# Second attention: the scores of the next group issued between the second and the third transposed pair of heads

## The diff under test

`transposes` takes the pairs that it is to issue. In each slot the first two pairs now come straight behind `values(G - 1)`, then `scores(G + 1)`, then the last two pairs. No instruction is added or taken away, and the waits stay with the instructions that had them. Programs of the other engines are the same.

```diff
-                def transposes(G):
-                    for r in range(per_ch):
+                def transposes(G, pairs_of_group):
+                    for r in pairs_of_group:
                         n = per_ch * G + r
                         pe.wait_ge(p_done, n + 1)
                         if n >= 2:
...
                 for G in range(ALL):
                     if G:
                         values(G - 1)
+
+                    transposes(G, range(2))
                     if G + 1 < ALL:
                         scores(*divmod(G + 1, groups))
-                    transposes(G)
+                    transposes(G, range(2, per_ch))
                     ahead.tensor(pe, ("xa1", G), quarters_at(G))
```

## What the kernel has to compute

```python
HEADS, DIM_Q, DIM_KV, INNER = 16, 512, 512, 512        # 32 features per head
q = shape(H @ Wq, Lq) * dph ** (-0.5)                  # H: layer norm of x, 8 x 64 x 512
k = shape(T @ Wk, Lkv)                                 # T: the context, 8 x 512 x 512
v = shape(T @ Wv, Lkv)
scores = jnp.einsum('bhqd,bhkd->bhqk', q, k)
ext = (1.0 - mask.astype(scores.dtype))[:, None, None, :] * jnp.finfo(scores.dtype).min
attn = jax.nn.softmax((scores + ext).astype(jnp.float32), axis=-1)
out = jnp.einsum('bhqk,bhkd->bhqd', attn, v)
return out.transpose(0, 2, 1, 3).reshape(B, Lq, INNER) @ Wo
```

## Baseline

| | |
|---|---|
| median of 3 runs | 1126.43 us |
| the profiled execution's own time | 1128.84 us |
| its span, first to last instruction | 1127.0 us |
| mean granted TensorE clock | 0.992 of full speed |
| PE busy over the span | 1086.2 us (96%) |
| DVE, ACT busy over the span | 540.5 us (48%), 469.8 us (42%) |
| the second attention's slots | about 846 to 974 us of the span |

### Its profile

One profiled execution on the slowest core, in us unless ns is written; L12 is line 12 of the kernel. 1 busy time (PEld: TensorE's weight loads), 2 busy tenths in 40 slices (PEclk: granted clock), 3 DMA queues, 4 the chain that ended last, 5 costly groups with the idle time before them and its releaser, 6 DMA issues. The chain is left out here.

```text
span 1127.0 us, 18338 instructions
## 1 busy us (share of the span) xinstructions
PE 1086.2 (96%) x7376; PEld 834.6 (74%) x7382; DVE 540.5 (48%) x1144; ACT 469.8 (42%) x894; POOL 246.2 (22%) x237
## 2 busy tenths in 40 slices
PE   7999999999999999999999999899999999799988
PEld 5657777777777777778887888667657766578867
DVE  5112323222224554364537222576726578748875
ACT  4433333345554333351202222285436677526521
POOL 0003434100000000050462673195002000064400
PEclk9999999999999999999999999999999999999989
DMA  8125565532423433351622330734376455140031
GB/s 312 49 96 213 187 226 204 203 130 98 170 95 96 139 106 126 104 176 58 262 75 75 91 96 19 289 136 158 118 279 244 151 207 209 58 156 1 2 149 38
DMA packets 62597, 157.90 MB, mean 140 GB/s; under 512 B 5808, under 2 KB 15152, under 8 KB 56880
## 3 DMA queue, kind: packets, MB, share of 16 engines
q1 hardware_dynamic: 51424, 127.09, 32.2%
q10 hardware_dynamic: 11088, 29.63, 7.2%
HBM read 109.51 MB, written 47.19 MB: 139 GB/s over the span
## 5 line engine op out<-in xcount | busy, mean ns | idle before, releaser
L232 PE MATMUL bank<-ahead_ctx_hi,ahead_w_hi 128*128 128x512 f32 x384 | 157.5, 410 | 9.0 <-DVE ahead_w_lo L841 8.2
L232 PE MATMUL bank<-ahead_ctx_hi,ahead_w_lo 128*128 128x512 f32 x384 | 151.0, 393 | 0.0
L232 PE MATMUL bank<-ahead_ctx_lo,ahead_w_hi 128*128 128x512 f32 x384 | 150.7, 392 | 0.0
L887 DVE COPY xa_q_all<-bank 128x128 f32<-128x128 f32 x32 | 9.3, 291 | 206.6 <-PE bank L684 206.6
L232 PE MATMUL bank<-xa_wv_hi,ahead_ctx_hi 128*128 128x512 f32 x256 | 99.8, 390 | 0.0
L232 PE MATMUL bank<-xa_wv_lo,ahead_ctx_hi 128*128 128x512 f32 x256 | 99.6, 389 | 0.0
L232 PE MATMUL bank<-xa_wv_hi,ahead_ctx_lo 128*128 128x512 f32 x256 | 99.6, 389 | 0.0
L466 ACT ACTIVATE xa_v<-bank 128x512 f32<-128x512 f32 x64 | 38.2, 598 | 133.8 <-PE bank L232 133.7
L232 PEld LDWEIGHTS bank<-ahead_ctx_hi,ahead_w_hi 128*128 128x128 f32 x384 | 72.9, 190 | 25.7 <-DVE ahead_ctx_lo L443 8.1
L232 PEld LDWEIGHTS bank<-ahead_ctx_hi,ahead_w_lo 128*128 128x128 f32 x384 | 72.6, 189 | 15.7
L232 PEld LDWEIGHTS bank<-ahead_ctx_lo,ahead_w_hi 128*128 128x128 f32 x384 | 72.9, 190 | 14.1 <-issue 0.2
(11 more groups left out here) (295 smaller groups left out, 2328.0 us busy)
## 6 DMA issues: line engine op xcount, KB each, us to landing
ahead_staging<-in_ff_w SPq DMA_DIRECT2D x32, 512.0 KB, 4.6
ahead_kv_d<-ahead_staging ACTq DMA_DIRECT2D x64, 256.0 KB, 2.4
xa_kv<-ahead_kv_d SPq DMA_DIRECT2D x16, 1024.0 KB, 7.3
xa_ctx_raw<-in_ctxT SPq DMA_DIRECT2D x32, 256.0 KB, 3.4
tiles_d<-ahead_staging SPq DMA_DIRECT2D x16, 512.0 KB, 3.7
ahead_ctx_d<-ahead_ctx_hi SPq DMA_DIRECT2D x6, 1024.0 KB, 4.8
ahead_ctx_d<-ahead_ctx_lo SPq DMA_DIRECT2D x6, 1024.0 KB, 7.3
ahead_ctx_hi<-ahead_ctx_d ACTq DMA_DIRECT2D x6, 1024.0 KB, 6.4
```

Of the source, the lines that this page charges most:

```text
L232: last = pe.matmul(out, lhsT[i], rhs[j], start=start and n == 0, stop=stop and n == 2)
L887: dve.tensor_copy(q_all[:, 2 * g:2 * g + 2, S * b:S * b + S], core.bank[BO][:, 0:2 * S].rearrange("p (c s) -> p c s", c=2)).then_inc(o_don ...
```

## Forecast, written ahead of the run

PE was taken to set the pace, DVE not far behind. Slots 0 to 4 and the longer ring in slots 5 to 14 summed to +10.4 us on 1126.4: 1136.8 us, chance 0.70, own range 1134 to 1139, wider 1131 to 1140.5.

## Timing with the edit

The kernel now needs 1.2% more time.

The changed kernel took 1140.32 us (median of 4 runs, 1139.27 to 1146.73) beside 1126.73 us before (4 runs, 1126.14 to 1128.05): ratio 1.0118, 95% interval 1.0086 to 1.0149. Beside the last experiments it was timed again: 1143.41 beside 1128.63 us, ratio 1.0131 (1.0112 to 1.0150). By the medians it is 13 to 15 us slower; forecast were 10.4. The ratios in this text are those on record; they are not quotients of the medians beside them and differ from those by up to 0.002.

What follows compares the result with a forecast made beforehand.

Steps and rivals of the forecast that it cites:

- The hole goes: PE's gap before the third transpose pair, waiting for ACT to free bank 4, disappears: 0.57 us gained per slot with scores.
- The `o_done` wait is uncovered: First transposes wait for DVE's copy to free bank 4, no longer hidden by scores: 0.86 us in every slot from 1.
- The seam: Transposes followed directly by scores on PE: 0.03 us taken, from a possible 0 to 0.57 us per slot.
- The ring of the late slots: Slots 5 to 14: DVE's round and PE's first transposes wait on each other through `copy_out`; 83.64 against 73.67 us.
- Plain rounds: Even slots 6 to 12, four of them: ACT's exponentials are the longer path, 7.87 us from T to T'.
- bias rounds: Odd slots 7 to 13, four with the next batch's bias: DVE's own work binds, 8.37 us each.
- update: Rounds 14 and 15, where DVE also does the update: 9.34 us each.
- T: Moment a slot's first transpose starts, T' the next slot's; the first mask was put at T + 2.21 us.
- PE's period of 7.37 us before: Slot length in slots 5 to 14 of the old kernel, 73.67 us over 10, read as PE's pace.
- The clock: Rival: TensorE's clock falls during longer waits; once or twice 1138.7 to 1140.6 us, chance 0.11; in most slots 0.02.
- The Trainium skill's rule: Transposes do not count as busy for the clock like other matmuls; falls in most of ten slots, +19 us, 1156.
- Nothing gives the time back: Behind the loop the next stage needs the finished tokens, so the whole +10.4 us stays in the total.

Runs made afterwards that it cites:

- e3: The changed kernel with LAST = 8 for LAST = 11, moving projection quarters from slots 9 to 11 to slots 4 to 7: 1152.92 us, ratio 1.0211.
- e7: The changed kernel with the next batch's mask bias computed for one of 512 columns, the rest left out: 1137.61 us in a single run.
- g1: The kernel before (old order) with one projection quarter, or three output matmuls, between second and third transpose pairs: 1127.29 beside 1128.05 us, ratio 0.9990.

## Looking back

### Why the prediction was right or wrong

1. *The hole goes*: right. No wait of the third pair in slots 0 to 14.
2. *The `o_done` wait is uncovered*: right in kind and size, 0.83 us read against 0.86.
3. *The seam*: undersized. First transpose to scores is 1.00 us, taken at 0.90; so slots 1 to 3 grew by 0.43 us, not 0.30. The rule used, the nearest seamless sequence, gave the low end; the 0 to 0.57 us that the prediction allowed for a seam held it.
4. *The ring of the late slots*: right. Plain rounds 8.0 us against 7.87 (the seam again), bias rounds 8.36 against 8.37, update 9.42 against 9.34; e3 and e7 show the ring and its parts by themselves. That the bias rounds came out to 0.01 us is luck: the first mask came at T + 2.31, not 2.21, and from it to the first reciprocal 2.92 us passed, not 3.03 (939.49, 941.80, 944.72). The prediction also read DVE's wait between copy and mask as 0.2 to 0.3 us beside the earlier trace rows, where the bracket says 0.56; in late slots it is 0.33, and the sum does not use it.
5. *PE's period of 7.37 us before*: wrong as a reason. The prediction took it for PE's own work. It is the length of the old ring as well: third pair to copy 0.66, 0.99, 2.12, 0.83, 0.60 and 0.73 us, with the 1.44 us from first to third pair, add up to 7.37, and g1 showed it by growing to 7.52 where PE had the same work. It left the forecast unharmed, as the new ring was summed by itself, but it hid that filling the hole could gain only in the early slots.
6. *The clock*: held as a rival at 0.13 in all, and it happened, once in the profiled run, at 0.78 us in slot 14 instead of 1.91, since it fell only after the first transposes. The two repeats put the ratio at 1.012 and 1.013, 3 to 4 us above the forecast's 1.0092. In the profiled run 2.0 us of this lie in the slots: 0.8 are the clock and 1.2 the seams. The rest lies outside these slots and differs from run to run. A clock under 1.00 in this stage was one of the prediction's own signs of being wrong, and it was met (0.60 from 974 to 978 us, and in the repeat in slots 14 and 15). The forecast had put the clock at nothing, and that step failed; the 1138.7 to 1140.6 us of the rival in which the clock falls once or twice are where 1140.32 lies.
7. *The Trainium skill's rule* ("TensorE: Matmul & The Clock Gate", Part 4: PE-mode transpose) that transposes don't count as busy like other matmuls: it would have given 1156 us, with the clock down in most of the ten late slots; it fell in one. With 4 quarters a slot the clock stayed at 1.00 (51.32 of 60 us busy). In e3, where nothing but transposes, scores and values was left, it did fall, after waits of 3 us. The trace can't part the two causes.
8. *Nothing gives the time back*: right within 1.6 us, which a higher clock in the next stage gave back in the profiled run.
9. *The total*: low. 1140.32 us is 3.5 over the forecast, outside the prediction's own 1134 to 1139 and only 0.2 us inside the wider 1131 to 1140.5; the repeat, 1143.41 with a before 2 us slower, lies outside that too. The mechanism is shown; that the number stayed inside is luck.

### What to carry to other kernels

Before moving a piece of work up past another, ask what the other was covering: here the scores hid the emptying of a bank that the next transposes share with the values. Then follow the result of the delayed piece through the other engines until it comes back as a wait on the first; if that ring's length is near the engine's own work, both orders must be priced as rings, and the gain is found by shortening the ring (another bank, an exponential in an idle gap), not by filling the engine's holes. In a slot whose length a ring sets, moving an engine's work about changes neither its idle time nor the total as long as nothing lands on the ring itself: the quarter ahead of the first transposes left slots 5 to 10 as they were, the one ahead of the third pair made late slots 0.15 us longer.

### What the runs showed of the hardware that was not expected

The same kernel's time moves with the mean granted clock of a run. The kernel before, on one chip, took 1124.5 us at 0.995, 1127.8 at 0.994 and 1130.6 at 0.991; the changed one 1141.2 at 0.989 and 1147.2 at 0.985. Inside this stage the falls of the profiled runs come behind waits of 2.2 to 3.05 us, but not behind each: the wait of 2.49 us in slot 14 was followed by one at 974 us, the two waits of 2.50 us in e7 by none. Why one such wait lowers the clock and the other does not was not settled. The clock also falls outside the stage, in every profile and in the kernel before too, so the scatter is not the change's alone.
